# The shared expert's down product from f16 parts in three products, in three of four groups

## The chip, the cores and the metric

The kernel runs on one core of one Trainium2 chip. The metric is the device time of one execution in microseconds (us). Three executions of the kernel before took 223.04, 223.26 and 223.44 us, so the median is 223.26 us. Five engines work side by side and wait for each other through semaphores: TensorE (PE; its weight loads are PEld), VectorE (DVE), ScalarE (ACT), GpSimd (POOL) and SyncE (SP, which here only starts transfers). Each takes its own instructions strictly in the order in which they are written.

## The reference, cut to what matters

The input `x` holds 16 batches of 128 tokens with 128 values. It goes through a mixture of experts with a shared expert, a Mamba-2 block and a quantised feed-forward block. All weights and results are f32. The change touches the shared expert alone:

```python
for e in range(E):                       # 4 experts, of which a batch has 2 with a weight above zero
    h = jax.nn.gelu(context_c @ ew1[e] + eb1[e], approximate=True)
    y = h @ ew2[e] + eb2[e]
    out = out + w_be[:, e][:, None, None] * mask[e][None, :, None] * y
shared = jax.nn.gelu(context_c @ sw1 + sb1, approximate=True) @ sw2 + sb2   # sw1 128x512, sw2 512x128
return out + shared
```

`out + shared` is the input of the Mamba block. The feed-forward block, which comes last, scales each token by its root mean square and its largest value before it rounds it to 8 bits: this is the "quantisation" below.

## The kernel before, in words

The 16 batches are worked on in four groups `g` of four batches (`GB = 4`, `GT = 512` columns). Everything lies in the on-chip memory; only the inputs, the outputs and a small round trip of the decays (`dA_row` out, `dA_bc` back, started by SP) are transfers. Nothing is scheduled by a program: the order on each engine is the order of the calls in its block. The main loop `for g in range(NG)` stands in each engine's block, and in pass `g` three groups are on their way: `f = g - 1` in the feed-forward block, `g` in the Mamba block, and `e = g + 1` in the experts. Ahead of the loop stands a prologue, in which the experts of group 0 are worked on.

The shared expert of a group is made in these steps:

- `shared_up(g, c)` on PE, for four chunks `c` of the hidden width: f16 parts of `sw1` times f16 parts of `x`, three products each (`three`: first by first, first by rest, rest by first).
- `shared_gelu(g, c)` on ACT (L560): Gelu from PSUM into `hid_s`, f32, 128x512. `hid_s` has two buffers, for even and odd groups.
- `shared_down(g)` on PE (L1438): for each of the four batches and four chunks one f32 matmul of 128x128x128, `hid_s` by `down`, 16 in all, added up in `bank[3]`. Four small matmuls add the biases (L1443, from `w_mask_T`, which GpSimd makes in `bias_weights`, and `b2_parts`).
- `copy_shared(g)` on ACT (L581) takes `bank[3]` to `c_grp`, to which VectorE adds the routed experts (L957).

In pass `g`, PE calls `shared_down(g + 1)`; `shared_up(g + 2, c)` stands at the end of the pass, and so does `shared_gelu(g + 2, c)` on ACT. The next pass begins, on ACT, with `step_exp` (a table load at L606 and an exponential at L610), `step_log` and `decay_exp` (L618), which with VectorE's L1022 to L1039 make the decays `dA_all` of the group. PE needs them at `transpose_dA` (L1520), in the midst of the convolution products.

The same pass begins on GpSimd with `quant_power(g - 1, 0)` (L474 and L476), which gives `rr`, the root of the feed-forward block's first quantisation of group `g - 1`. VectorE waits for `rr` in `scales_in(g - 1, 0)` (L1157), and this stands between `step_sizes(g)` (L1017) and `step_sums(g)` (L1022) in its order:

```python
                step_sizes(g)
                if f >= 0:
                    scales_in(f, 0)
                step_sums(g)
                step_decays(g)
                if f >= 0:
                    round_1(f)
                decay_starts(g)
```

## Time and profile before

| | |
|---|---|
| median of three executions | 223.26 us |
| the profiled execution | 222.98 us, of which the span is 221.2 us and 1.78 us lie around it |
| PE matmul busy | 193.7 us (88%) |
| DVE busy | 164.8 us (75%) |
| ACT busy | 145.5 us (66%) |
| POOL busy | 57.7 us (26%) |
| chain that ended last | PE 50%, DVE 23%, ACT 14%, issue 6%, POOL 2% |

The span runs from the first to the last instruction of the profiled execution. The chain is followed back from the last instruction, at each step to what released it. "Issue" is time in which an engine waited for nothing that the profile shows. The granted TensorE clock was 0.967 of full speed over the span. An f32 matmul of 128x128 leaves two records in the trace, so the 16 matmuls of a group read as x32. The passes begin on ACT, by the table load of L606, at 41.44, 83.30, 124.88 and 165.07 us.

### The profile page before, as it was taken

What the parts mean: (1) busy time and instruction counts of PE and PEld (TensorE: products, weight loads), DVE (VectorE), ACT (ScalarE), POOL (GpSimd) and SP (SyncE); (2) the same over time, 40 slices, a digit from 0 to 9 for tenths busy, and PEclk for the clock granted to TensorE, in tenths of its full rate; (3) what the DMA queues carried; (4) which work ended last, traced back from release to release, by engine and by line L of the source; (5) the groups of instructions that cost most, each with busy time, mean ns of one, the idle gap of its engine ahead of it and who ended that gap; (6) DMA issues with size and microseconds to landing.
All of it is one profiled execution on the core that took longest, in us unless ns stands there. A gap on an engine that the chain in (4) does not pass through costs nothing.

```text
span 221.2 us, 5055 instructions
## 1 busy us (share of the span) xinstructions
PE 193.7 (88%) x1691; PEld 148.4 (67%) x1691; DVE 164.8 (75%) x422; ACT 145.5 (66%) x356; POOL 57.7 (26%) x98
## 2 busy tenths in 40 slices
PE   7958999899699989999999999899969989858544
PEld 3527998459579854788997449799854677723442
DVE  0998853474894247889996696999968876799972
ACT  2776695699536578999745789995356371598502
POOL 6605319643000322310231243020422000253100
PEclk9999999999999999999999999999997999996975
DMA  6996000014000000400000008000001000000002
GB/s 169 352 243 190 12 4 0 3 25 166 3 0 3 0 0 3 163 34 0 3 3 0 0 1 237 4 4 3 0 3 47 0 0 4 0 0 1 3 27 68
DMA packets 10248, 9.84 MB, mean 44 GB/s; under 512 B 2018, under 2 KB 8400, under 8 KB 9840
## 3 DMA queue, kind: packets, MB, share of 16 engines
q1 hardware_dynamic: 9564, 9.36, 13.8%
q8 instruction: 15, 0.25, 0.5%
q0 software_dynamic: 80, 0.14, 0.2%
q10 hardware_dynamic: 580, 0.02, 0.2%
q14 instruction: 9, 0.07, 0.1%
HBM read 8.44 MB, written 1.07 MB: 43 GB/s over the span
## 4 chain that ended last, share of the span: by engine, by line
PE 50%; DVE 23%; ACT 14%; issue 6%; POOL 2%; DVEq 0%; ACTq 0%
PE bank L1472 7%; PE bank L1414 5%; PE bank L1416 4%; PE bank L1415 4%; PE bank L1587 3%; PE bank L1438 3%; PE bank L1544 3%; DVE amax L1192 3%; PE bank L1546 3%; PE bank L1545 3%; DVE c_grp L957 2%; PE bank L1598 2%; ACT h_buf L692 2%; PE bank L1514 2%; DVE qk L1166 2%
## 5 line engine op out<-in xcount | busy, mean ns | idle before, releaser
L572 ACT ACTIVATE hid<-bank,slot_bias 128x128 f32<-128x128 f32 x128 | 36.4, 379 | 14.3 <-PE bank L1416 14.1
L1472 PE MATMUL bank<-down,hid 128*128 x256 | 35.3, 281 | 0.1
L1414 PE MATMUL bank<-x_hi,up_hi 128*128 128x128 f16 (+1 forms) x144 | 29.9, 238 | 3.8 <-DVE up_lo L843 2.7
L1472 PEld LDWEIGHTS bank<-down,hid 128*128 128x128 f32 x256 | 31.1, 192 | 0.5 <-issue 0.4
L1415 PE MATMUL bank<-x_lo,up_hi 128*128 128x128 f16 (+1 forms) x144 | 29.7, 237 | 0.0
L1416 PE MATMUL bank<-x_hi,up_lo 128*128 128x128 f16 (+1 forms) x144 | 29.7, 237 | 0.0
L1414 PEld LDWEIGHTS bank<-x_hi,up_hi 128*128 (+1 forms) x144 | 14.2, 99 | 7.5 <-issue 5.9
L462 POOL TENSOR_TENSOR y_r<-y_ms,minus_half 128x4 f32<-128x4 f32 (+1 forms) x5 | 5.3, 1061 | 50.8 <-DVE y_ms L1123 50.8
L1087 DVE TENSOR_TENSOR_SCAN mixer<-dA_bc,ident 128x512 f32<-128x512 f32 x12 | 14.0, 1207 | 3.9 <-DMA dA_bc<-dA_dram 3.9
L1057 DVE SCALAR_TENSOR_TENSOR xbc<-bank,conv_w_sb,xbc 128x508 f32<-128x508 f32 (+2 forms) x24 | 16.2, 728 | 0.6 <-ACT xbc L626 0.5
L1438 PE MATMUL bank<-down,hid_s 128*128 128x128 f32 x128 | 15.0, 276 | 0.8 <-ACT hid_s L560 0.8
L1438 PEld LDWEIGHTS bank<-down,hid_s 128*128 128x128 f32 x128 | 14.8, 192 | 1.0 <-issue 0.9
L1416 PEld LDWEIGHTS bank<-x_hi,up_lo 128*128 (+1 forms) x144 | 14.0, 98 | 1.9
L1415 PEld LDWEIGHTS bank<-x_lo,up_hi 128*128 (+1 forms) x144 | 14.1, 98 | 1.0
L474 POOL TENSOR_SCALAR ms<-ssq 128x4 f32<-128x4 f32 (+1 forms) x10 | 2.7, 268 | 42.7 <-ACT h_sq L699 25.5
L560 ACT ACTIVATE hid_s<-bank,cols 128x512 f32<-128x512 f32 x16 | 10.7, 693 | 3.5 <-PE bank L1416 3.5
L1544 PE MATMUL bank<-c_hi,in_hi 128*128 128x512 f16 (+3 forms) x32 | 12.3, 385 | 0.0
L1545 PE MATMUL bank<-c_lo,in_hi 128*128 128x512 f16 (+3 forms) x32 | 12.1, 379 | 0.0
L1546 PE MATMUL bank<-c_hi,in_lo 128*128 128x512 f16 (+3 forms) x32 | 12.1, 378 | 0.0
L1587 PE MATMUL bank<-mixer,x_dt 128*64 128x128 f32 x128 | 9.1, 279 | 2.1 <-DVE mixer L1094 2.1
L968 DVE SCALAR_TENSOR_TENSOR c_lo<-bank,c_hi 128x256 f16<-128x256 f32 x8 | 3.4, 422 | 10.1 <-ACT c_hi L585 10.1
L1187 DVE SCALAR_TENSOR_TENSOR h_buf<-bank,qk,b_sb 128x512 f32<-128x512 f32 x12 | 8.5, 745 | 3.1 <-PE bank L1674 3.1
(276 smaller groups left out, 489.1 us busy)
## 6 DMA issues: line engine op xcount, KB each, us to landing
dA_bc<-dA_dram SPq DMA_DIRECT2D x3, 1024.0 KB, 4.8
x_tok<-in_x SPq DMA_DIRECT2D x4, 256.0 KB, 4.4
up_nat<-in_L_cond_ew SPq DMA_DIRECT2D x2, 512.0 KB, 5.8
out_dram<-y_out SPq DMA_DIRECT2D x3, 256.0 KB, 2.3
w_nat<-in_L_ffn_w SPq DMA_DIRECT2D x2, 256.0 KB, 3.9
in_nat<-in_L_attn_in_proj_w SPq DMA_DIRECT2D x1, 384.0 KB
up_nat<-in_L_cond_sw SPq DMA_DIRECT2D x1, 256.0 KB, 5.2
down<-in_L_cond_sw SPq DMA_DIRECT2D x1, 256.0 KB, 6.7
```

The costliest lines, as they stand in the source:

```text
L572: ins = act.activation(hid[:, u % 4, at], bank[u % 2][:, at], ACT.Gelu_apprx_tanh, bias=slot_bias[:, b, k, c:c + 1], scale=1.0 / (XS * WS))
L1057: ins = v.scalar_tensor_tensor(out=acc, in0=raw, scalar=conv_w_sb[:, j, k:k + 1], in1=acc, op0=ALU.mult, op1=ALU.add)
L1087: v.tensor_tensor_scan(out=mixer[:, b, :], data0=decays, data1=ident4[:, :, :].rearrange("p h t -> p (h t)"), initial=0.0, op0=ALU.mult, o ...
L1414: mm(dst, w_hi, m_hi, start=True, stop=False)
L1415: mm(dst, w_hi, m_lo, start=False, stop=False)
L1416: return mm(dst, w_lo, m_hi, start=False, stop=True)
L1438: mm(bank[3][:, b * DM:(b + 1) * DM], hid_s[:, g % 2, c, b * L:(b + 1) * L], down[:, E * H + c * DM:E * H + (c + 1) * DM], start=(b + c == ...
L1472: ins = mm(dst, hid[:, u % 4, c * L:(c + 1) * L], down[:, bass.ds(e_at[u] + c * DM, DM)], start=(c == 0), stop=(c == HC - 1))
L1544: mm(dst[:, :, to], in_hi[:, w], hi[:, :, of], start=(k == 0), stop=False)
L1545: mm(dst[:, :, to], in_hi[:, w], lo[:, :, of], start=False, stop=False)
L1546: ins = mm(dst[:, :, to], in_lo[:, w], hi[:, :, of], start=False, stop=(k == KW - 1))
L1587: ins = mm(bank[4 + p][lo:lo + HD, at:at + L], x_dt[:, b, h * HD:(h + 1) * HD], mixer[:, b, h * L:(h + 1) * L], start=(g < LAST), stop=(g ...
```

## The change

The down product of groups 1, 2 and 3 is made from f16 parts, as the up product is. Group 0 keeps its f32 product.

- ACT, in the prologue: `down` of the shared expert is multiplied in place by 8 x 1024 (`down_scaled`), and later its first f16 part `down_hi` is written over the memory of `sw1`, which is no longer read then. VectorE makes the rest, `down_lo`, in one instruction of 128x512.
- ACT, at the end of the prologue for group 1 and at the end of passes 0 and 1 for groups 2 and 3: four more instructions of 128x512, `shared_first(g, c)`, f32 in, f16 out (`hs_hi` = 8 x `hid_s`).
- GpSimd, at the start of passes 0, 1 and 2, for the group `g + 1`: four times a pair, `shared_second`. The first of a pair multiplies `hid_s` by 8 in place (128x512, f32), the second takes `hs_hi` from it (`hs_lo`, f16). The second waits for the first. The eight stand ahead of `quant_power(g - 1, 0)`.
- PE: 48 f16 matmuls of 128x128 take the place of 16 f32 ones in each of three groups; `shared_down` waits for `hs_lo_ready` and, once, for `down_lo_ready`; in group 0 it waits for `down_scaled`.
- The biases are scaled to match: one instruction more on GpSimd (5x128) and one on VectorE (69x80), both small, in the prologue. `copy_shared` divides by the scale in the same instruction.
- `hid_s` has one buffer; `shared_gelu` of groups 2 and 3 waits until GpSimd has done with the chunk of the group before.

```diff
-        hid_s = sb("hid_s", [P, 2, HC, GT])
+        hid_s = sb("hid_s", [P, HC, GT])
+        hs_hi = sb("hs_hi", [P, HC, GT], f16)
+        hs_lo = sb("hs_lo", [P, HC, GT], f16)
+
+        down_hi = up_nat[:, E, 0:H // 2].bitcast(f16)
+        down_lo = up_nat[:, E, H // 2:H].bitcast(f16)
...
+            def shared_second(g, c):
+
+                pool.wait_ge(s["hs_hi_ready"], (g - 1) * HC + c + 1)
+                if g > 1:
+                    pool.wait_ge(s["down_s_done"], g)
+                order.link(pool.tensor_scalar(hid_s[:, c, :], hid_s[:, c, :], HS, None, ALU.mult))
+                pool.tensor_tensor(hs_lo[:, c, :], hid_s[:, c, :], hs_hi[:, c, :], ALU.subtract).then_inc(s["hs_lo_ready"], 1)
...
             for g in range(NG):
+                if g < LAST:
+                    for c in range(HC):
+                        shared_second(g + 1, c)
                 if g:
                     quant_power(g - 1, 0)
                 residual(g)
...
-                if g >= 2:
-                    act.wait_ge(s["down_s_done"], g - 1)
-                act.activation(hid_s[:, g % 2, c, :], shared_bank(g, c)[:, :], ACT.Gelu_apprx_tanh, bias=col(C_SB1 + c),
+                if g == 1:
+                    act.wait_ge(s["down_s_done"], 1)
+                elif g:
+                    act.wait_ge(s["hs_lo_ready"], (g - 2) * HC + c + 1)
+                act.activation(hid_s[:, c, :], shared_bank(g, c)[:, :], ACT.Gelu_apprx_tanh, bias=col(C_SB1 + c),
                                scale=1.0 / (XS * WS)).then_inc(s["gelu_s_done"], 1)
+
+            def shared_first(g, c):
+                act.wait_ge(s["gelu_s_done"], g * HC + c + 1)
+                if g > 1:
+                    act.wait_ge(s["down_s_done"], g)
+                act.activation(hs_hi[:, c, :], hid_s[:, c, :], ACT.Copy, scale=HS).then_inc(s["hs_hi_ready"], 1)
...
                 if c < 3:
                     x_first(c + 1)
+            act.wait_ge(s["down_s_in"], 16)
+            act.activation(down[:, E * H:], down[:, E * H:], ACT.Copy, scale=HS * DS).then_inc(s["down_scaled"], 1)
             slot_gelu(0, 0)
...
             magnitudes()
+            act.wait_ge(s["down_scaled"], 1)
+            act.wait_ge(s["up_lo_ready"], 1)
+            act.activation(down_hi, down[:, E * H:], ACT.Copy, scale=1.0 / HS).then_inc(s["down_hi_ready"], 1)
             slot_gelu(0, 4)
...
             shared_gelu(1, 3)
+            for c in range(HC):
+                shared_first(1, c)
...
                 if e < LAST:
                     shared_gelu(e + 1, 2)
                     shared_gelu(e + 1, 3)
+                    for c in range(HC):
+                        shared_first(e + 1, c)
...
             in_second(3)
+            dve.wait_ge(s["down_hi_ready"], 1)
+            v.scalar_tensor_tensor(out=down_lo, in0=down[:, E * H:], scalar=1.0 / HS, in1=down_hi,
+                                   op0=ALU.mult, op1=ALU.subtract).then_inc(s["down_lo_ready"], 1)
             add_slots(0, 0)
...
+                    pe.wait_ge(s["down_scaled"], 1)
+                if g:
+                    pe.wait_ge(s["hs_lo_ready"], g * HC)
+                    pe.wait_ge(s["down_lo_ready"], 1)
                 for b in range(GB):
+                    to = bank[3][:, b * DM:(b + 1) * DM]
                     for c in range(HC):
-                        mm(bank[3][:, b * DM:(b + 1) * DM], hid_s[:, g % 2, c, b * L:(b + 1) * L],
-                           down[:, E * H + c * DM:E * H + (c + 1) * DM], start=(b + c == 0), stop=False)
+                        at, w = slice(b * L, (b + 1) * L), slice(c * DM, (c + 1) * DM)
+                        if g:
+                            mm(to, hs_hi[:, c, at], down_hi[:, w], start=(b + c == 0), stop=False)
+                            mm(to, hs_hi[:, c, at], down_lo[:, w], start=False, stop=False)
+                            mm(to, hs_lo[:, c, at], down_hi[:, w], start=False, stop=False)
+                        else:
+                            mm(to, hid_s[:, c, at], down[:, E * H + c * DM:E * H + (c + 1) * DM], start=(b + c == 0), stop=False)
```

The order on GpSimd around the turn from pass 0 to pass 1, in the kernel before (line numbers are its own; L467 is `add_b2(0)`, L474 and L476 are `quant_power(0, 0)`, L433 is `residual(1)`, L425 is `bias_weights(2)`):

```order
L467 TENSOR_TENSOR res<-r_grp,b_sb 128x512 [waits r_grp_ready]
L474 TENSOR_SCALAR ms<-ssq 128x4 [waits ssq1]
L476 TENSOR_TENSOR rr<-ms,minus_half 128x4 [waits p_order]
L433 TENSOR_TENSOR res<-c_grp,x_tok 128x512 [waits dA_ready,y_added]
L425 TENSOR_TENSOR w_mask_T<-w_T,mask_T 69x512 [waits down_s_done]
```

The same place in the changed kernel, with its own line numbers (L443 and L444 are `shared_second(2, c)`, L490 and L492 are `quant_power(0, 0)`):

```order
L483 TENSOR_TENSOR res<-r_grp,b_sb 128x512 [waits r_grp_ready]
L443 TENSOR_SCALAR hid_s<-hid_s 128x512 [waits down_s_done,hs_hi_ready]
L444 TENSOR_TENSOR hs_lo<-hid_s,hs_hi 128x512 [waits p_order]
L443 TENSOR_SCALAR hid_s<-hid_s 128x512 [waits down_s_done,hs_hi_ready]
L444 TENSOR_TENSOR hs_lo<-hid_s,hs_hi 128x512 [waits p_order]
L443 TENSOR_SCALAR hid_s<-hid_s 128x512 [waits down_s_done,hs_hi_ready]
L444 TENSOR_TENSOR hs_lo<-hid_s,hs_hi 128x512 [waits p_order]
L443 TENSOR_SCALAR hid_s<-hid_s 128x512 [waits down_s_done,hs_hi_ready]
L444 TENSOR_TENSOR hs_lo<-hid_s,hs_hi 128x512 [waits p_order]
L490 TENSOR_SCALAR ms<-ssq 128x4 [waits ssq1]
L492 TENSOR_TENSOR rr<-ms,minus_half 128x4 [waits p_order]
L449 TENSOR_TENSOR res<-c_grp,x_tok 128x512 [waits dA_ready,y_added]
```

Eight instructions of 128x512 stand ahead of the two small ones that make `rr`. The first of them waits for `hs_hi_ready`, which ACT signals.

The order on ACT at the same turn, in the kernel before (L585 is `first_parts(1, 1)`, L560 `shared_gelu(2, 2)` and `shared_gelu(2, 3)`, L606 to L618 the decays of group 1):

```order
L585 ACTIVATE c_hi<-bank 128x256 [waits c_T_psum]
L560 ACTIVATE hid_s<-bank,cols 128x512 [waits down_s_done,up_s_done] x2
L606 ACT_TABLE_LOAD
L610 ACTIVATE dt_t<-dt_t 128x16 [waits dt_in]
L614 ACTIVATE dt_t<-dt_t 128x16 [waits dt_w]
L618 ACTIVATE dA_all<-dt_t 128x16 [waits dt_mul]
```

And in the changed kernel:

```order
L614 ACTIVATE c_hi<-bank 128x256 [waits c_T_psum]
L582 ACTIVATE hid_s<-bank,cols 128x512 [waits hs_lo_ready,up_s_done] x2
L589 ACTIVATE hs_hi<-hid_s 128x512 [waits down_s_done,gelu_s_done] x4
L635 ACT_TABLE_LOAD
L639 ACTIVATE dt_t<-dt_t 128x16 [waits dt_in]
L643 ACTIVATE dt_t<-dt_t 128x16 [waits dt_w]
```

The four first parts come between the last Gelu and the table load with which the decays begin.

## Rows read from the trace of the kernel before

**Rows 1.** Chain that ended last, in order of time: start, us, what.
```profile
52.59 3.57 PE bank L1438 x32
```

**Rows 2.** Timeline of PE: start, us, engine, line, operation [idle before <-releaser].
```profile
50.21 0.22 PE L1414 MATMUL bank<-x_hi,up_hi 128*128 128x128 f16 x1
...
51.49 0.22 PE L1416 MATMUL bank<-x_hi,up_lo 128*128 128x128 f16 x1
...
99.71 0.23 PE L1414 MATMUL bank<-x_hi,up_hi 128*128 128x128 f16 x1 [0.61 <-ACT hid L572]
```

**Rows 3.** Timeline of POOL and ACT at the start of pass 1.
```profile
80.42 0.25 POOL L474 TENSOR_SCALAR ms<-ssq 128x4 f32<-128x4 f32 x1 [5.08 <-ACT e_sq L676]
80.75 1.04 POOL L476 TENSOR_TENSOR rr<-ms,minus_half 128x4 f32<-128x4 f32 x1
...
82.02 1.26 ACT L560 ACTIVATE hid_s<-bank,cols 128x512 f32<-128x512 f32 x2
83.30 1.28 ACT L606 ACT_TABLE_LOAD   x1
```

**Rows 4.** Timeline of DVE and PE in pass 1.
```profile
83.71 0.15 DVE L1157 SCALAR_TENSOR_TENSOR qm<-rr,inv 128x4 f32<-128x4 f32 x1
84.84 0.17 DVE L1022 TENSOR_SCALAR dt_t<-dt_t 128x16 f32<-128x16 f32 x1 [0.97 <-ACT dt_t L610]
...
87.14 0.07 DVE L1039 MEMSET dA_all<- 1x16 f32 x1
...
87.53 0.27 PE L1520 MATMUL bank<-ident,dA_all 128*16 128x128 f32 x1
```

**Rows 5.** Groups by line and shape, POOL and ACT: us busy, mean ns.
```profile
L446 POOL TENSOR_SCALAR h_buf<-w_nat,wscale 128x512 f32<-128x512 f32 x2 | 1.4, 692 | 8.7 <-DVEq L993 8.7
L448 POOL TENSOR_SCALAR w_q<-h_buf 128x512 bf16<-128x512 f32 x2 | 3.0, 1495 | 0.2
L447 POOL TENSOR_SCALAR h_buf<-h_buf 128x512 f32<-128x512 f32 x2 | 3.9, 1932 | 0.2
L425 POOL TENSOR_TENSOR w_mask_T<-w_T,mask_T 69x512 f16<-69x512 f32 x4 | 4.1, 1036 | 1.9 <-DVEq L934 1.9
L433 POOL TENSOR_TENSOR res<-c_grp,x_tok 128x512 f32<-128x512 f32 x4 | 5.2, 1297 | 18.8 <-DVE dA_all L1039 18.8
L534 ACT ACTIVATE up_hi<-up_nat 128x512 f16<-128x512 f32 x5 | 2.9, 625 | 0.6 <-DMA up_nat<-in_L_cond_ew 0.6
```

**Rows 6.** Timeline of POOL in the prologue.
```profile
41.15 1.20 POOL L494 TENSOR_SCALAR D_diag<-ident,D_col 128x128 f32<-128x128 f32 x2
```

**Rows 7.** Timeline of DVE in pass 2.
```profile
126.42 0.17 DVE L1022 TENSOR_SCALAR dt_t<-dt_t 128x16 f32<-128x16 f32 x1 [0.66 <-ACT dt_t L610]
```

**Rows 8.** Chain that ended last: the same f16 matmuls of 512 columns at either clock.
```profile
166.11 0.45 PE bank L1414
...
169.12 0.22 PE bank L1545
```

**Rows 9.** Windows of PE alone: us, PE busy (x), granted clock, DMA share, GB/s.
```profile
166.00:167.00 1.00, 1.00 (x8) 0.50 0.00 0
```

**Rows 10.** Timeline of ACT, PE and DVE in pass 0.
```profile
41.44 1.28 ACT L606 ACT_TABLE_LOAD   x1
...
47.91 0.69 ACT L638 ACTIVATE xbc<-bank,cols 128x512 f32<-128x512 f32 x1 [0.31 <-PE bank L1546]
...
45.68 0.27 PE L1520 MATMUL bank<-ident,dA_all 128*16 128x128 f32 x1
...
52.95 1.22 DVE L1087 TENSOR_TENSOR_SCAN mixer<-dA_bc,ident 128x512 f32<-128x512 f32 x1 [3.71 <-DMA dA_bc<-dA_dram]
56.75 0.28 DVE L997 COPY uw<-bank 16x128 f32<-16x128 f32 x1 [0.28 <-PE bank L1800]
```

**Rows 11.** Timeline of ACT and PE in the prologue.
```profile
19.13 1.19 ACT L572 ACTIVATE hid<-bank,slot_bias 128x128 f32<-128x128 f32 x4
...
19.39 3.81 PE L1438 MATMUL bank<-down,hid_s 128*128 128x128 f32 x32 [0.77 <-ACT hid_s L560]
```

More of the change, by code:

```diff
@@ L61, in build @@
     XS, WS, CS, IS = 8.0, 1024.0, 8.0, 64.0
+    HS, DS = 8.0, 1024.0
+    BW, BS = 128.0, HS * DS / 128.0
     XC = JI
@@ L243, in build @@
             w_mask_T_ready up_hi_ready up_lo_ready u_psum u_ready uw_psum uw_ready
-            up_s_done gelu_s_done up_done gelu_done down_s_done down_done y_s_copied y_added res_ready
+            up_s_done gelu_s_done hs_hi_ready hs_lo_ready down_scaled down_hi_ready down_lo_ready up_done gelu_done down_s_done down_done y_s_copied y_added res_ready
             c_T_psum c_hi_ready c_lo_ready dt_psum dt_in dt_exp dt_w dt_ln dt_mul dA_ready dA_T_psum dA_row_ready dA_psum D_diag_ready
@@ L481, in _ @@
             for lo in (0, 32):
-                order.link(pool.tensor_copy(b2_parts[lo:lo + E + 1, :], b2_rows[lo:lo + E + 1, :]))
+                order.link(pool.tensor_scalar(b2_parts[lo:lo + E + 1, :], b2_rows[lo:lo + E + 1, :], BS, None, ALU.mult))
+            order.link(pool.tensor_scalar(b2_rows[64:NR, :], b2_rows[64:NR, :], BS, None, ALU.mult))
             order.link(pool.tensor_copy(b2_first[64:NR, :], b2_rows[64:NR, :]))
@@ L580, in copy_shared @@
                     act.wait_ge(s["res_ready"], g)
-                act.copy(c_grp[:, :, :].rearrange("p b d -> p (b d)"), bank[3][:, :]).then_inc(s["y_s_copied"], 1)
+                act.activation(c_grp[:, :, :].rearrange("p b d -> p (b d)"), bank[3][:, :], ACT.Copy, scale=1.0 / (HS * DS))\
+                    .then_inc(s["y_s_copied"], 1)
             def first_parts(g, p):
@@ L928, in _ @@
                                  ALU.mult))
+            link(v.tensor_scalar(w_own[:, :, :], w_own[:, :, :], BW, None, ALU.mult))
             link(v.tensor_reduce(w_row[:, :], w_own[:, :, :], AX.X, ALU.add))
```

## The prediction, on record before the kernel was run

> **What bounds the kernel now.** I read first the page's busy shares and the chain that ended last. PE is busy for 88% of the span and makes half of the chain, so work taken from it looks like time won. But the chain changes engines all the time, so the next question is which wait ends last where PE's saving falls. The chain has the 16 f32 matmuls of `shared_down(1)` as one piece of 3.57 us [rows 1]. For the same products in groups 2 and 3, the timeline of PE shows that after them it stood still for 0.61 us until ACT's Gelu of a slot was ready [rows 2]: there ACT is late, and PE's saving only lengthens that wait.
>
> Then I read the place at which the new GpSimd work enters. At the turn to pass 1, POOL makes `ms` and `rr` from 80.42 to 81.79, ACT ends its last Gelu at 83.28 and loads the table at 83.30 [rows 3]. VectorE uses `rr` at 83.71 without a wait, and goes on at 84.84 with L1022, which waited for ACT. The decays are ready at 87.14 + 0.07 = 87.21 and PE begins their transpose at 87.53, so PE has 0.32 us to spare against this chain [rows 4]. POOL's low share (26%) says nothing on this: what counts is that `rr` stands behind whatever is put ahead of it.
>
> **What PE saves.** The 24 f16 matmuls between 50.21 and 51.49 start every (51.49 - 50.21) / 23 = 0.056 us [rows 2]. 48 of them are 2.67 us against 3.57 [rows 1]: 0.90 us in each of three groups, 2.7 us at most.
>
> **What the new pairs on GpSimd take.** The first of a pair multiplies 128x512 in f32 by a constant. The trace has three instructions of this kind and size, at 0.69 (multiply and add), 1.50 (maximum, bf16 out) and 1.93 us (subtract and minimum, in place) [rows 5]. The only one that multiplies and does nothing else is of 128x128: two in 1.20 us, 0.60 each [rows 6]. With 0.25 us for 4 elements [rows 3] that is (0.60 - 0.25) / 124 = 2.8 ns an element and 1.68 us for 512. I take 1.6 us, between this and the 1.50, and keep 0.69 and 1.93 as ends. The Trainium skill ("GPSIMD Engine Reference", section 4.1, Engine selection) has one-input work roughly at line rate on GpSimd, and its section 3.1 measures 769 ns for a tight loop over 512 elements; by that the first of a pair would be 0.77 us, and the total, as an estimate, 2 x 4 x 0.83 = 6.6 us less. The 0.69 row agrees with it and the other three rows do not. The second of a pair, a subtraction of two tensors, lies between the f16 result of 69x512 (1.04) and the f32 sum of 128x512 (1.30) [rows 5]; I take 1.2. Between the two stands a wait of 0.08 us, as from `ms` to `rr` (80.67 to 80.75). A pair is 1.6 + 0.08 + 1.2 = 2.88 us, four are 11.5 us; the ends are 4 x (0.69 + 0.08 + 1.04) = 7.2 and 4 x (1.93 + 0.08 + 1.30) = 13.2.
>
> **Pass 1.** ACT makes the first parts from 83.28 on; one takes 0.63 us by the f16 copies of the same shape [rows 5], so POOL starts at about 84.0. It ends the pairs at 95.5, and `rr` comes 1.37 later, at 96.9. VectorE stands at L1157 all that time. Behind it in its order are `step_sums`, `step_decays`, `round_1` and `decay_starts`; behind PE's transpose are the rest of the convolution, the transpose of the quantised group, z and all else. L1157 runs at 96.95 and L1022 at 97.1 instead of 84.84: 12.3 us later. PE is 12.3 - 0.32 = 12.0 us later at its transpose. ACT's own four copies (4 x 0.6 = 2.4 us ahead of the table load) lie wholly within this stall, since VectorE asks ACT for the exponential only at 97.1; without the stall they would be up to 2.4 us themselves. Nothing can be caught up: what precedes the transpose on PE was on the chain already, and what follows waits for it.
>
> **PE's clock after the stall.** In the trace of before, the f16 matmuls of 512 columns took 0.45 us at 166.11 and were back at 0.22 from 169.12 on [rows 8]. The granted clock was 0.50 of full in between, 1.2 of 2.4 GHz [rows 9], after PE had waited much of the time before. These 3.0 us held 1.5 us of work. A stall of 12 us is longer than any idle stretch there, so I expect the lower clock when PE resumes, in dense convolution products that set the end. I take the same 1.5 us for each stall; no fall of the clock gives 0, twice such a stretch 3.0.
>
> **Pass 2** is the same: POOL starts 0.7 us after ACT's 124.86, and L1022 moves from 126.42 [rows 7] to 138.7, 12.3 us; 12.0 for PE, and 1.5 for the clock. The saving of `shared_down` (0.90 each) I count as nothing in both, by the wait on ACT behind it [rows 2].
>
> **Pass 0** has no `rr` to be late. Here ACT's four copies count: the table load moves from 41.44 by 2.3 to 43.8, the decays with it. PE's transpose (45.68) is then 1.3 us late, and ACT's second silu (47.91, after 0.31 of waiting) 2.3 - 0.3 = 2.0 [rows 10]. PE's z product follows from it. The pairs begin when POOL has ended L494 at 42.35 [rows 6] and end at 53.9; `shared_down(1)` would start at 52.4 + 2.0 = 54.4, so they are just in time; at the long end (55.6) it would wait 1.2 us. Does PE's saving of 0.90 show here? VectorE's scans wait for the broadcast decays until 52.95, which come 2.3 us later with the rest; VectorE was idle only 0.28 us before the condition's copy at 56.75 [rows 10], so it is late by 2.3 - 0.28 = 2.0 itself, and the saving is hidden. I take 2.0; counted in full it would be 1.1.
>
> **Prologue.** `down_scaled` on ACT runs between the fourth Gelu and the Gelus of slot 0 (19.13), and PE's `shared_down(0)` at 19.39 had waited for the fourth Gelu [rows 11]. It starts at 19.13 + 0.63 + 0.08 = 19.84 instead: 0.45 us. `down_hi` on ACT, `down_lo` on VectorE (one instruction of 128x512 each, some 0.6 us) and the two small scalings lie beside PE's dense slot work between 24 and 36 us; I count 0 for them. If that cover failed, they would be up to 0.6 us.
>
> **Sum.** 0.45 + 2.0 + 2 x (12.0 + 1.5) = 29.5 us. The profiled execution took 222.98 us, so 252.5; it was 0.28 below the median of three, so 252.8 for the median. A difference of 0.2% (0.45 us) is about what a measurement of this kernel can tell from none.
>
> **The rivals.**
> *A cheap multiplication.* If a multiplication alone runs like the multiply and add of 0.69 us, four pairs are 4 x (0.69 + 0.08 + 1.2) = 7.9 us, and each stall 3.6 us shorter: 223.26 + 29.5 - 7.3 = 245.5 us. For it speaks that this row is the one with a multiplication in it; against it that L494, a bare multiplication, took 0.60 us for a quarter of the elements. Chance 0.14. (The Trainium skill's "GPSIMD Engine Reference", section 4.1, is on this side.)
> *Dear pairs or a long half clock.* With 1.93 and 1.30 each stall is 13.2 - 11.5 = 1.7 longer, and with twice the stretch at 1.2 GHz 1.5 more: 252.8 + 2 x 3.2 + 0.3 in pass 0 = 259.5. For it speaks the in-place f32 row of 1.93; against it that this one does two operations. Between this end and the forecast I see 0.2.
> *Only ACT's part counts.* The stall does not arise, because `rr` isn't what VectorE is late for: the pairs would end by 84.84 less 1.6, which needs them before their own inputs (84.0). Then ACT's 2.3 us in each pass remain: 0.45 + 3 x 2.0 gives 229.7. Chance 0.02.
> *Faster.* PE's down product decides in all three groups: 3 x 0.90 less the 0.45 of the prologue gives 223.26 - 2.25 = 221.0. For it speaks that PE is 88% busy and has this product on its chain [rows 1]. It would need four pairs in under the 0.8 us from 84.0 to 84.84, from which point on each further microsecond on POOL is one of the pass. The cheapest row makes them 7.2. Chance 0.01.
> The forecast itself has 0.63, with its own spread of 249 to 256.
>
> **How the numbers follow.** The range takes in the cheap multiplication and the dear pairs, without the last bit of the long clock: 245 to 259. Faster by over 0.2%: 0.01; within 0.2%: 0.01; slower: 0.98.
>
> **What would show each step.** In the changed kernel's waits, VectorE's L1157 (of another number there) waits for POOL's `rr` twice, over 9 us each; the pairs stand gapless on POOL ahead of `ms`, with 1.5 to 1.7 and 1.1 to 1.3 us; PE is idle by about 12 us ahead of the transpose of the decays in passes 1 and 2, and by 1.3 us in pass 0; the granted clock falls to 0.5 in or behind these gaps and the convolution's matmuls behind them take 0.43 us for some 3 us; ACT's table load follows the last Gelu by 2.4 us; PE's 48 products take 2.7 us. It is wrong if VectorE doesn't stand at L1157, if a pair takes under 2 us, or if the gap on PE is much shorter than four pairs.

## The result and the profile after

The changed kernel took 256.45 us (median of four executions, 256.30 to 259.12), the kernel before 223.15 us beside it (222.65 to 223.44). The ratio is 1.153, 95% interval 1.147 to 1.158. The forecast was 252.8 us, range 245 to 259. Executions of one kernel differ by 2 to 4 us (the kernel before ran between 221.6 and 225.5 us over 23 of them), so the parts below are read inside one profiled execution and not from totals.

The profiled execution took 256.52 us against 222.98, 33.5 us more. The head of its page, and two lines of its chain:

```profile
span 254.8 us, 5217 instructions
PE 200.6 (79%) x1739; PEld 151.9 (60%) x1739; DVE 169.0 (66%) x424; ACT 152.8 (60%) x370; POOL 91.1 (36%) x123
...
PE 41%; DVE 21%; ACT 14%; POOL 10%; issue 6%; DMA 2%; DVEq 0%; ACTq 0%; POOLq 0%
PE bank L1524 9%; POOL hid_s L443 5%; PE bank L1639 4%; POOL hs_lo L444 4%; PE bank L1456 3%; DVE amax L1231 3%; PE bank L1458 3%; PE bank L1457 3%; PE bank L1650 2%; DMA dA_bc<-dA_dram 2%; DVE mixer L1126 2%; ACT hid_s L582 2%; DVE c_grp L
```

POOL went from 2% of the chain to 10%, nearly all of it by the two new lines L443 and L444, though POOL is busy only 36% of the span. Its new groups (us busy, mean ns of one):

```profile
L443 POOL TENSOR_SCALAR hid_s<-hid_s 128x512 f32<-128x512 f32 x12 | 17.9, 1495 | 17.8 <-ACT hs_hi L589 16.9
L444 POOL TENSOR_TENSOR hs_lo<-hid_s,hs_hi 128x512 f16<-128x512 f32 x12 | 13.9, 1156 | 1.0
```

The waits of the same execution (waited in total, times, longest):

```profile
DVE qm L1196 <- POOL rr L492: 24.6, 2, 12.7
PE bank L1572 <- DVE dA_all L1078: 23.6, 3, 11.3
```

That is the forecast's mechanism: VectorE waits twice for `rr`, PE three times for the decays. In the timeline of pass 1, POOL, ACT, DVE and PE in turn, one sees how the wait is handed on:

```profile
90.78 1.50 POOL L443 TENSOR_SCALAR hid_s<-hid_s 128x512 f32<-128x512 f32 x1 [8.55 <-ACT hs_hi L589]
92.36 1.16 POOL L444 TENSOR_TENSOR hs_lo<-hid_s,hs_hi 128x512 f16<-128x512 f32 x1
93.60 1.49 POOL L443 TENSOR_SCALAR hid_s<-hid_s 128x512 f32<-128x512 f32 x1
...
102.34 1.04 POOL L492 TENSOR_TENSOR rr<-ms,minus_half 128x4 f32<-128x4 f32 x1
...
90.06 2.19 ACT L589 ACTIVATE hs_hi<-hid_s 128x512 f16<-128x512 f32 x4
92.27 1.28 ACT L635 ACT_TABLE_LOAD   x1
...
103.42 0.16 DVE L1196 SCALAR_TENSOR_TENSOR qm<-rr,inv 128x4 f32<-128x4 f32 x1 [12.72 <-POOL rr L492]
103.50 0.17 DVE L1061 TENSOR_SCALAR dt_t<-dt_t 128x16 f32<-128x16 f32 x1
...
105.94 0.38 PE L1572 MATMUL bank<-ident,dA_all 128*16 128x128 f32 x1 [11.34 <-DVE dA_all L1078]
```

Pairs follow each other every 93.60 - 90.78 = 2.82 us. In the kernel before `rr` was ready before VectorE came for it [rows 3, 4]. Now DVE stands 12.72 us for it and PE 11.34.

**Where each microsecond went.** To compare the kernels part by part I mark each pass at the same instruction, the start of VectorE's second `c_lo` of the group. "Last" is the part from the fourth mark to the end of the span. The first row here is the kernel before:

```profile
82.15 0.42 DVE L968 SCALAR_TENSOR_TENSOR c_lo<-bank,c_hi 128x256 f16<-128x256 f32 x1 [0.95 <-ACT c_hi L585]
```

and this the changed one:

```profile
89.05 0.42 DVE L1007 SCALAR_TENSOR_TENSOR c_lo<-bank,c_hi 128x256 f16<-128x256 f32 x1 [0.95 <-ACT c_hi L614]
```

The marks are 40.30, 82.15, 123.74, 165.08 in the kernel before and 41.46, 89.05, 145.93, 200.30 in the changed one. Differences of marks, up to the end of the span, in us:

| | to the first mark | pass 0 | pass 1 | pass 2 | last |
|---|---|---|---|---|---|
| before | 40.30 | 41.85 | 41.59 | 41.34 | 56.12 |
| after | 41.46 | 47.59 | 56.88 | 54.37 | 54.50 |
| difference | +1.16 | +5.74 | +15.29 | +13.03 | -1.62 |
| forecast | +0.45 | +2.0 | +13.5 | +13.5 | 0 |

A second point in each pass tells a delay of the decays from what comes behind it: PE's transpose of the decays. In the kernel before it starts 5.38 us behind the mark in all three passes (87.53 - 82.15 in pass 1). In the changed one it starts 6.58, 16.89 and 16.78 us behind it, so 1.20, 11.51 and 11.40 us of the differences lie ahead of it and the rest behind.

The differences add up to 33.6. The two stalled passes were forecast within 1.8 us; pass 0 was not: it cost nearly three times its term. The experiments below had to show why, and whether ACT's copies, POOL's pairs and PE's products have the parts that the forecast gave them.

### The profile page after: what moved, and what is told of

It is laid out like the page before. It is cut to its first block, busy times and chain, and to the rows that moved or that the text cites. A ratio compares the mean times of both kernels' runs of the same rounds, so it can differ in the third digit from the quotient of the medians.

```text
span 254.8 us, 5217 instructions
## 1 busy us (share of the span) xinstructions
PE 200.6 (79%) x1739; PEld 151.9 (60%) x1739; DVE 169.0 (66%) x424; ACT 152.8 (60%) x370; POOL 91.1 (36%) x123
## 4 chain that ended last, share of the span: by engine, by line
PE 41%; DVE 21%; ACT 14%; POOL 10%; issue 6%; DMA 2%; DVEq 0%; ACTq 0%; POOLq 0%
PE bank L1524 9%; POOL hid_s L443 5%; PE bank L1639 4%; POOL hs_lo L444 4%; PE bank L1456 3%; DVE amax L1231 3%; PE bank L1458 3%; PE bank L1457 3%; PE bank L1650 2%; DMA dA_bc<-dA_dram 2%; DVE mixer L1126 2%; ACT hid_s L582 2%; DVE c_grp L996 2%; PE bank L1596 2%; PE bank L1597 2%
## 5 line engine op out<-in xcount | busy, mean ns | idle before, releaser
L1524 PE MATMUL bank<-down,hid 128*128 x256 | 37.2, 291 | 0.1
L1456 PE MATMUL bank<-x_hi,up_hi 128*128 128x128 f16 (+1 forms) x144 | 31.6, 246 | 5.3 <-DVE up_lo L881 2.7
L1524 PEld LDWEIGHTS bank<-down,hid 128*128 128x128 f32 x256 | 32.8, 200 | 0.9 <-issue 0.7
L1458 PE MATMUL bank<-x_hi,up_lo 128*128 128x128 f16 (+1 forms) x144 | 31.4, 245 | 0.0
L1457 PE MATMUL bank<-x_lo,up_hi 128*128 128x128 f16 (+1 forms) x144 | 31.4, 245 | 0.0
L443 POOL TENSOR_SCALAR hid_s<-hid_s 128x512 f32<-128x512 f32 x12 | 17.9, 1495 | 17.8 <-ACT hs_hi L589 16.9
L1196 DVE SCALAR_TENSOR_TENSOR qm<-rr,inv 128x4 f32<-128x4 f32 (+1 forms) x10 | 2.6, 264 | 24.8 <-POOL rr L492 24.6
L1126 DVE TENSOR_TENSOR_SCAN mixer<-dA_bc,ident 128x512 f32<-128x512 f32 x12 | 16.4, 1403 | 3.6 <-DMA dA_bc<-dA_dram 3.6
L490 POOL TENSOR_SCALAR ms<-ssq 128x4 f32<-128x4 f32 (+1 forms) x10 | 2.9, 293 | 32.8 <-ACT h_sq L728 25.5
L444 POOL TENSOR_TENSOR hs_lo<-hid_s,hs_hi 128x512 f16<-128x512 f32 x12 | 13.9, 1156 | 1.0
L1597 PE MATMUL bank<-c_lo,in_hi 128*128 128x512 f16 (+3 forms) x32 | 13.6, 424 | 0.0
```

The source lines that it names most:

```text
L443: order.link(pool.tensor_scalar(hid_s[:, c, :], hid_s[:, c, :], HS, None, ALU.mult))
L444: pool.tensor_tensor(hs_lo[:, c, :], hid_s[:, c, :], hs_hi[:, c, :], ALU.subtract).then_inc(s["hs_lo_ready"], 1)
L1126: v.tensor_tensor_scan(out=mixer[:, b, :], data0=decays, data1=ident4[:, :, :].rearrange("p h t -> p (h t)"), initial=0.0, op0=ALU.mult, o ...
L1456: mm(dst, w_hi, m_hi, start=True, stop=False)
L1457: mm(dst, w_hi, m_lo, start=False, stop=False)
L1458: return mm(dst, w_lo, m_hi, start=False, stop=True)
```

## The experiments

Each profiled execution is read by the same marks. The column of medians holds 4 to 12 executions, the other columns one. A fall of PE's granted clock can lie in any column, and is named below where a reading rests on it.

| kernel | median us | to first mark | pass 0 | pass 1 | pass 2 | last |
|---|---|---|---|---|---|---|
| e1, PE's products alone | 224.02 | 40.73 | 41.36 | 41.59 | 42.12 | 56.1 |
| e2, no POOL pairs | 232.44 | 44.18 | 44.41 | 43.41 | 43.15 | 56.15 |
| e3, `rr` ahead of the pairs | 238.04 | 41.45 | 47.81 | 46.50 | 44.65 | 54.5 |
| e4, PE kept at work in the stalls | 255.6 | 43.55 | 47.49 | 53.08 | 53.63 | 56.15 |
| e5, no multiplication | 240.84 | 41.37 | 44.59 | 48.56 | 47.43 | 56.25 |
| e6, before, product by D beside the scan | 223.98 | 40.62 | 43.17 | 41.60 | 41.56 | 54.45 |
| e7, after, product by D behind the scans | 256.44 | 43.53 | 44.62 | 55.11 | 54.59 | 56.05 |
| e8, no multiplication, all moved | 227.16 | 40.78 | 43.17 | 42.63 | 42.90 | 56.1 |
| e9, e8 without the subtractions | 224.48 | 42.98 | 42.10 | 41.94 | 40.99 | 56.0 |
| e10, e8 with later subtractions | 223.83 | 41.79 | 41.51 | 41.93 | 41.00 | 54.5 |

**e1: is PE's saving hidden?** The kernel before, with 48 f16 products in place of the 16 f32 ones in groups 1 to 3 (on f16 tiles that are there already, so the values are not the reference's). Apart from that only ACT's copy of the result takes a scale.

```diff
-    mm(bank[3][:, b * DM:(b + 1) * DM], hid_s[:, g % 2, c, b * L:(b + 1) * L], down[...], ...)
+    mm(to, x_hi[:, at], up_hi[:, w], start=(b + c == 0), stop=False)
+    mm(to, x_hi[:, at], up_lo[:, w], start=False, stop=False)
+    mm(to, x_lo[:, at], up_hi[:, w], start=False, stop=False)
```

> The kernel before, with PE's part of the change alone: in groups 1 to 3 the 16 f32 products are 48 f16 ones, of tiles that lie ready (the parts of x and of sw1 stand for the hidden values and the down weights, so the shared expert's down product is another one; no new work on ACT, GpSimd or VectorE). If PE's saving is hidden behind ACT and VectorE, as the prediction has it: 222.5 to 223.4 us. If PE's product decides the passes: 223.2 - 2.7 = 220.5 us.

224.02 us, ratio to the kernel before 1.003 (0.998 to 1.008): above the 223.4 expected at most, and far from the rival's 220.5. Pass 1 took 41.59, to the hundredth what it took before, and pass 0 0.49 less. Pass 2 took 0.78 more, with a granted clock of 0.66 from 142 to 147 us, where the kernel before has full clock. The wait behind the products shows where the saving went, in the timeline of PE:

```profile
99.63 0.23 PE L1415 MATMUL bank<-x_hi,up_hi 128*128 128x128 f16 x1 [1.49 <-ACT hid L572]
```

In the kernel before this wait was 0.61 [rows 2]; it is 0.88 longer, which is the 0.90 saved. The saving is real on PE and worth nothing to pass 1.

**e2: what do ACT's copies cost by themselves?** The changed kernel without the pairs on POOL; the third product takes the first parts instead of the rests.

```diff
-                if g < LAST:
-                    for c in range(HC):
-                        shared_second(g + 1, c)
```

> The changed kernel without GpSimd's eight instructions a group (the rests are left out, the third product takes the first part again). My theory, that rr behind the pairs is the stall: both stalls of 11.3 us and all falls of the clock behind them go, ACT's copies remain. 223.2 + 1.2 (prologue) + 3 x 2.0 = 230.4 us, 229 to 232, and VectorE's wait for rr is gone. Rival, that the f16 parts on ACT and the added PE waits cost most of it: above 240 us.

232.44 us, ratio 1.035 (1.025 to 1.045), 0.4 above the range expected; its first mark came 3.88 us late. VectorE no longer waits for `rr`. The three passes are 2.56, 1.82 and 1.81 us over before: that is what four copies ahead of ACT's table load cost once no stall covers them. In passes 1 and 2 all of it lies ahead of the decays' transpose (1.82 and 1.83). In pass 0 VectorE's first scan starts 2.05 later behind the mark than before; the other 0.5 came behind it, where the granted clock was 0.50 from 67 to 70 us. So both parts of the change are dear, but they share their cost in passes 1 and 2.

**e3: is it the order alone?** The pairs behind `quant_power(g - 1, 0)`.

```diff
+                if g:
+                    quant_power(g - 1, 0)
                 if g < LAST:
                     for c in range(HC):
                         shared_second(g + 1, c)
-                if g:
-                    quant_power(g - 1, 0)
```

> The changed kernel with all its work; on GpSimd only the two small instructions of rr (quant_power(g-1, 0)) come ahead of the four pairs instead of behind them. My theory: the wait of VectorE for rr is 0 in passes 1 and 2; what is left is the prologue (1.2), pass 0 as it is (5.7) and 2.0 us of ACT in each of passes 1 and 2, with up to 1.9 us in each where the times_D product on GpSimd now falls on VectorE's scans: 234 to 238 us. Rival, that the amount of GpSimd work and its contention with VectorE is what costs, not its place: above 248 us.

238.04 us, ratio 1.064 (1.051 to 1.077): 18 us back by two instructions in another order. But pass 1 is 4.9 over before where e2 has 1.8. PE waited 3.16 us at the decays. The timelines of POOL, DVE and PE in that kernel show why:

```profile
94.02 0.43 DVE L1061 TENSOR_SCALAR dt_t<-dt_t 128x16 f32<-128x16 f32 x1 [3.04 <-ACT dt_t L639]
95.31 2.12 DVE L1211 TENSOR_SCALAR q_f<-e_grp,qm 128x128 f32<-128x128 f32 x4
...
95.39 1.21 POOL L444 TENSOR_TENSOR hs_lo<-hid_s,hs_hi 128x512 f16<-128x512 f32 x1
96.68 1.67 POOL L443 TENSOR_SCALAR hid_s<-hid_s 128x512 f32<-128x512 f32 x1
...
97.97 0.28 PE L1572 MATMUL bank<-ident,dA_all 128*16 128x128 f32 x1 [3.16 <-DVE dA_all L1078]
```

L1061 took 0.43 us where it takes 0.17 in the changed kernel, and four instructions of L1211 took 2.12, which take 0.87 in the changed kernel (at 104.53 us, with none of POOL's pairs beside them). Here they ran beside POOL's pairs. That is a second effect, which the forecast did not have. The two together are 1.51 us longer; with the 1.82 of e2 they make 3.33, by which PE's transpose is late in pass 1. In pass 2 it is 3.34 late, and that is the whole of the pass's 3.31. The other 1.6 us of pass 1 came behind the transpose, where the granted clock was 0.59 from 98 to 101 us.

**e4: what does the lower clock cost?** The changed kernel with 100 bf16 products of 256 columns into an unused part of a bank, on PE ahead of the decays' transpose in passes 1 and 2.

```diff
+                if g:
+                    pe.wait_ge(s["dt_in"], g + 1)
+                    for _ in range(100):
+                        mm(bank[3][:, 256:512], identb[:, :], w1_qT[:, 0:256], start=True, stop=True)
                 transpose_dA(g)
```

> The changed kernel; in passes 1 and 2 PE runs 100 bf16 matmuls of 256 columns (about 10.7 us at the full clock) into an unused part of a bank while it would stand still ahead of the transpose of the decays. The stall stays as long. If the lower clock behind the stalls is on the path: 256.4 - 2.8 (pass 1) - 1.75 (pass 2) = 251.9 us, granted clock 1.00 through both. If it is hidden: 256.4 us. If the matmuls outlast the stall it ends later instead.

251.19 to 256.24 us, median 255.58, where 251.9 was expected if the clock is on the path: only the shortest of the four executions agrees. Windows of the changed kernel first (us; PE, PEld, DVE, ACT, POOL busy; granted clock; DMA share; GB/s):

```profile
98.00:105.00 7.00, 0.00 (x0) 0.00 (x0) 1.34 (x9) 0.57 (x3) 5.05 (x5) 0.50 0.00 0
105.00:110.00 5.00, 4.06 (x11) 1.54 (x12) 4.89 (x14) 2.99 (x4) 2.30 (x2) 0.50 0.02 5
...
122.00:125.00 3.00, 3.00 (x20) 2.77 (x22) 3.00 (x4) 2.91 (x11) 0.00 (x0) 0.50 0.00 0
```

and of e4:

```profile
98.00:105.00 7.00, 7.00 (x67) 6.28 (x65) 0.00 (x0) 0.00 (x0) 6.50 (x7) 1.00 0.01 2
105.00:110.00 5.00, 4.59 (x34) 3.02 (x33) 4.25 (x18) 3.56 (x6) 2.36 (x3) 1.00 0.01 3
```

With PE at work the clock stays at full through the whole of pass 1, and the pass takes 53.08 instead of 56.88: 3.8 us. What is left over the kernel before, 11.49, is the delay of the transpose (11.51 in the changed kernel). The 3.8 us are more than the 2.8 that the half clock behind the stall cost, because the changed kernel's clock falls a second time in that pass, from 122 to 125 us. Pass 2 gained only 0.7, as the clock fell later in that pass instead (0.72 in the window from 174 to 180). The profiled total moved little because the first mark came 2.1 us later (43.55) and the last part took 1.65 more. So the clock's part is shown for pass 1, in one execution; for pass 2 the run leaves it open.

**e5: how much is the multiplication?** With `HS` at 1 it is not needed.

```diff
-    HS, DS = 8.0, 1024.0
+    HS, DS = 1.0, 8192.0
...
-                order.link(pool.tensor_scalar(hid_s[:, c, :], hid_s[:, c, :], HS, None, ALU.mult))
```

> The changed kernel with the hidden values' scale at 1 instead of 8 (the down weights' is 8192 instead of 1024), so the first instruction of each pair on GpSimd isn't needed and is left out; everything else stays in place. My theory: each of the two stalls is shorter by 4 x (1.49 + 0.08) = 6.3 us, from 11.3 to 5.0; in pass 0 GpSimd is through with the big product times_D before VectorE's first scan, so the scan is back at 1.2 us (-2.4) and PE's clock doesn't fall there (up to -2.6). 256.4 - 12.6 - 5.0 = 238.8 us, down to 235 if the clock doesn't fall in the shorter stalls. Rival, that the stall comes from the wait and not from the time of the pairs: above 250 us.

240.84 us, ratio 1.080 (1.073 to 1.087), 2 us above the expected 238.8: 15.6 us less than the changed kernel by twelve instructions fewer, eight of them in the stalls. The timeline of its pass 1:

```profile
87.68 4.50 POOL L443 TENSOR_TENSOR hs_lo<-hid_s,hs_hi 128x512 f16<-128x512 f32 x4 [8.53 <-ACT hs_hi L588]
...
93.68 0.16 DVE L1195 SCALAR_TENSOR_TENSOR qm<-rr,inv 128x4 f32<-128x4 f32 x1 [6.07 <-POOL rr L491]
```

VectorE's wait fell from 12.72 to 6.07, by 6.65; four multiplications and the four gaps between them and the subtractions are 4 x (1.50 + 0.08) = 6.3. The length of the stall follows POOL's queue almost one to one. In pass 0 3.0 us were won as well, with no `rr` there: two scans took 2.34 us, as before, and were no longer caught (next).

**e6 and e7: why was pass 0 so dear?** In the changed kernel's pass 0, DVE and POOL:

```profile
56.28 4.70 DVE L1126 TENSOR_TENSOR_SCAN mixer<-dA_bc,ident 128x512 f32<-128x512 f32 x2 [3.64 <-DMA dA_bc<-dA_dram]
...
55.90 1.04 POOL L433 TENSOR_TENSOR w_mask_T<-w_T,mask_T 69x512 f16<-69x512 f32 x1
56.90 1.90 POOL L473 TENSOR_TENSOR xD<-xbc,D_col 128x1024 f32<-128x1024 f32 x1
...
65.44 1.97 PE L1639 MATMUL bank<-mixer,x_dt 128*64 128x128 f32 x16 [4.32 <-DVE mixer L1133]
```

Two scans took 4.70 us; the first alone 3.59, where one takes 1.22 [rows 10]. POOL's pairs had pushed the bias and the product by D (L473) to where the scans run. The first scan was issued at 56.28, and POOL was busy without a gap until 58.80; 58.80 + 1.22 = 60.02 is close to the scan's end at 56.28 + 3.59 = 59.87. PE then waited 4.32 us for the scans' results, against 1.67 in the kernel before.

e6 puts the same meeting into the kernel before: `times_D(0)` waits until the scans can start.

```diff
                     pool.wait_ge(s["out_ready"], 1)
+                    pool.wait_ge(s["dA_in"], 16)
```

> The kernel before; in pass 0 GpSimd's times_D (two inputs in the on-chip memory, 128x1024) waits for the broadcast decays, so that it begins with VectorE's first scan instead of ending before it. Nobody waits for it until 10 us later. If GpSimd's product blocks the scan: the first scan takes 1.2 + 1.9 = 3.1 us, and the time is 223.1 + 1.9 = 225.0 us, up to 2.6 more where PE's clock falls. If the long scan in the changed kernel had another cause: 1.2 us and 223.1 us.

223.98 us, ratio 1.002 (0.998 to 1.006): no difference in the total that the spread lets through, and not the 225.0 expected of a blocked scan. In its timeline the meeting is there:

```profile
52.66 3.99 DVE L1088 TENSOR_TENSOR_SCAN mixer<-dA_bc,ident 128x512 f32<-128x512 f32 x2 [3.11 <-DMA dA_bc<-dA_dram]
52.73 2.85 POOL L458 TENSOR_TENSOR xD<-xbc,D_col 128x1024 f32<-128x1024 f32 x1 [5.42 <-DMA dA_bc<-dA_dram]
```

The scans rose from 2.34 to 3.99 and the product by D from 1.89 to 2.85. Here the scan came first by 0.07 us, took its usual time (the second starts at 53.80), and POOL lost 0.96; then POOL had its turn and the second scan took 2.85. Pass 0 grew by 1.32 us, with a granted clock of 0.50 from 61 to 64 us. The profiled execution had no fall of the clock in the last part (54.45 against 56.12), which hides it there; whether the same hides it in the median is not shown.

e7 takes the meeting out of the changed kernel: `times_D(0)` waits for the two scans.

```diff
                     pool.wait_ge(s["out_ready"], 1)
+                    pool.wait_ge(s["scan_done"], 2)
```

> The changed kernel; in pass 0 times_D on GpSimd waits until VectorE has done two scans. All else stays, the stalls of passes 1 and 2 too. If times_D beside the scan is what my sum for pass 0 missed: 2.4 us of the scan and up to 2.6 us of PE's lower clock behind it go: 251.5 us, 251 to 254. If not: 256.4 us.

Its scans took 2.46 us and pass 0 44.62 instead of 47.59: 2.97 us back, to within 0.2 of e2, which has none of the pairs. The total, 256.44 (254.26 to 257.34), did not move, where 251.5 was expected. In the profiled execution the first mark came 2.07 us later than in the changed kernel and the last part took 1.55 more, with falls of the clock in both. So the gain rests on pass 0 alone, but not on one run: the three kernels whose scans were caught took 47.59, 47.81 (e3) and 47.49 (e4) there, the three whose scans were not 44.41 (e2), 44.59 (e5) and 44.62. Pass 0's 5.74 us are the blocked scan, with the half clock behind it, with 3.0, and 2.6 to 2.8 for the rest, mostly ACT's copies.

**e8, e9 and e10: is that all?** If ACT's copies ahead of the table load, POOL's queue ahead of `rr`, the multiplication, and the meetings are the whole cost, a kernel that places them elsewhere must be back at 223 us. e8 drops the multiplication, spreads POOL's subtractions, puts two of ACT's four copies beside the Gelus and two behind its logarithm and silu, and moves the scaling of `down` and its parts away from the prologue's chain.

```diff
                 if g < LAST:
-                    for c in range(HC):
-                        shared_second(g + 1, c)
+                    shared_second(g + 1, 0)
                 if g:
                     quant_power(g - 1, 0)
+                if g < LAST:
+                    shared_second(g + 1, 1)
+                    shared_second(g + 1, 2)
                 residual(g)
...
+                shared_second(g + 1, 3)
...
                 step_log(g)
+                if g < LAST:
+                    shared_first(e, 2)
...
                 silu_bc(g, 0)
+                if g < LAST:
+                    shared_first(e, 3)
```

> The changed kernel with all of its products, without the multiplication, and each addition put where its engine was idle: rr ahead of three of the four rests; ACT's first parts 0 and 1 behind their Gelus, 2 between the logarithm and the last exponential of the decays, 3 between the two silus; the scaling of the down weights and their parts in idle time of ACT and VectorE in the prologue. Theory: what is left of the change is its saving on PE, of which the run with PE's part alone showed 0.5 us in pass 0 and none in pass 1: 222.5 to 224 us, no difference that can be told. Rival, that GpSimd's subtractions beside VectorE cost by themselves: above 226 us.

227.16 us, ratio 1.017 (1.011 to 1.022): not the 222.5 to 224 of the theory, but on the rival's side of 226. Every pass is still 1.0 to 1.6 over before, and PE's transpose of the decays is 0.87, 0.69 and 0.69 us late; pass 2 has a granted clock of 0.57 from 146 to 150 us besides. In its timeline of pass 1:

```profile
87.65 1.16 POOL L443 TENSOR_TENSOR hs_lo<-hid_s,hs_hi 128x512 f16<-128x512 f32 x1 [2.94 <-ACT hs_hi L593]
87.67 1.81 DVE L1217 TENSOR_SCALAR q_f<-e_grp,qm 128x128 f32<-128x128 f32 x4
...
90.02 0.28 PE L1578 MATMUL bank<-ident,dA_all 128*16 128x128 f32 x1 [0.53 <-DVE dA_all L1084]
```

The four `q_f` took 1.81 us; beside a subtraction of 1.16 us they are about 0.94 longer. In its pass 0 two steps on `dt` took 1.08 us each where they take 0.17 and 0.18. Is that the rest? e9 leaves the subtractions out, all else as e8 (the third product takes the first parts, and what waited for the rests waits for them):

```diff
-                if g < LAST:
-                    shared_second(g + 1, 0)
...
-                if g < LAST:
-                    shared_second(g + 1, 1)
-                    shared_second(g + 1, 2)
...
-                shared_second(g + 1, 3)
```

> The same kernel as the one with no multiplication and every addition moved into idle time (227.16 us), but GpSimd's subtractions are left out: the third product takes the first parts in place of the rests, so the values are not the reference's. Theory (what was left there, 1.04 to 1.56 us in each pass, is VectorE's small steps made longer by the subtractions beside them): VectorE's steps on dt take 0.17 and 0.18 us again in pass 0 and the four additions of pass 1 take 0.87; each pass is within 0.3 us of before's 41.85, 41.59 and 41.34, the time 222.5 to 224.0. Rival (ScalarE's copies still cost, wherever they stand): each pass stays 1.0 to 1.5 us above before, time 226 to 227.5 with the small steps short.

224.48 us, ratio 1.0005 (0.996 to 1.005), passes at +0.25, +0.35 and -0.35. PE's transpose is at 5.38, 5.39 and 5.38 us behind the mark, as before, and the steps on `dt` of pass 0 take 0.17 again. So the subtractions were what made the decays late in e8, and ACT's copies do not delay them where they stand now. The median is just above the expected 224.0; the profiled execution had its first mark 2.68 us late, with a granted clock of 0.50 from 18 to 24 us.

e10 keeps the subtractions and moves them to where VectorE reads PSUM, behind the residual:

```diff
                 if g < LAST:
                     shared_second(g + 1, 0)
                 if g:
                     quant_power(g - 1, 0)
-                if g < LAST:
-                    shared_second(g + 1, 1)
-                    shared_second(g + 1, 2)
+                if g:
+                    shared_second(g + 1, 1) if g < LAST else None
                 residual(g)
...
-                shared_second(g + 1, 3)
+                for c in range(2 if g else 1, HC):
+                    shared_second(g + 1, c)
```

> The same kernel with every addition moved (227.16 us), its subtractions complete, but placed once more: one stays ahead of the residual in pass 0 and two in passes 1 and 2, the others follow the residual, where VectorE reads its inputs from PSUM (the taps of the convolution). Theory (only a subtraction beside an instruction of VectorE that has both inputs in SBUF costs): the step on dt in pass 0 that took 1.08 us twice takes 0.2 for at least one of the two, pass 0 falls by 0.7 to 1.5 us, passes 1 and 2 stay as they are within 0.3: 225.3 to 226.7 us. Rival (the subtractions cost wherever they stand, through the order of GpSimd's other steps: the product by D comes later and meets the scan): pass 0 stays at 43.2 or rises, the scan's pair takes over 3.0 us, time 227 to 229.

223.83 us, ratio 1.0032 (1.0004 to 1.0059), passes at -0.34, +0.34 and -0.34: better than I expected (225.3 to 226.7), as all three passes came back, not pass 0 alone. With the third subtraction moved behind the residual too, `q_f` takes 0.86 us again in pass 1, and the transpose is on time in all three passes (5.38, 5.38, 5.39). Its timeline of pass 0, POOL and DVE:

```profile
47.70 3.40 POOL L443 TENSOR_TENSOR hs_lo<-hid_s,hs_hi 128x512 f16<-128x512 f32 x3
...
45.03 0.17 DVE L1070 SCALAR_TENSOR_TENSOR dt_t<-dt_t 128x16 f32<-128x16 f32 x1
...
48.32 2.66 DVE L1102 SCALAR_TENSOR_TENSOR xbc<-bank,conv_w_sb,xbc 128x504 f32<-128x504 f32 x4
54.37 2.43 DVE L1132 TENSOR_TENSOR_SCAN mixer<-dA_bc,ident 128x512 f32<-128x512 f32 x2 [3.39 <-DMA dA_bc<-dA_dram]
```

Three subtractions lie beside four taps of the convolution, which take one input from PSUM (`bank`), and neither is longer for it: 3.40 / 3 = 1.13 us, and 2.66 / 4 = 0.67 for a tap. The whole of the changed computation now costs 0.3% (0.04% to 0.6%), and brings nothing, as e1 had suggested. No version that I ran beats the kernel before.

## Why the prediction was right, and where it missed

The mechanism, the place and the size of the main loss were as forecast; the sum was 3.65 us short of the median. That it was not further off was partly luck: the terms were 5.8 us short together, and the last part, 1.62 us shorter by a clock that did not fall there, took some of it back. Step by step:

- **PE's saving hidden**: right. e1 shows no gain in the total, and in pass 1 the wait on ACT took up 0.88 of the 0.90 us.
- **The pair**: 2.82 us against 2.88. The multiplication took 1.50 (forecast 1.6), the subtraction 1.16 (1.2). The cheap multiplication, the rival at 245.5, is out: L443 took the time of the kernel before's L448, not the 0.69 of L446 [rows 5]. The Trainium skill ("GPSIMD Engine Reference") has one-input work roughly at line rate on GpSimd (section 4.1, Engine selection) and a tight loop over 512 elements at 769 ns (section 3.1); 1.50 us is twice that, and here the measurement decides.
- **The stalls**: 12.0 us forecast for PE; its transpose was 11.51 and 11.40 late, with 11.34 and 11.23 of idle time ahead of it. Right.
- **Clock in the stalls**: 1.5 each was too small in pass 1. The granted clock was at 0.50 when PE resumed at 105.94, and the f16 matmuls of 512 columns started every 0.43 us until 111.62, 5.7 us of half speed with 2.8 us lost. The clock fell again from 122 to 125 us, which the forecast did not have at all. Both falls together cost 3.8, by e4. In pass 2 it was 162.71 to 166.2, about 1.75 lost. The term was mis-sized in pass 1 because it was taken from a single fall in the kernel before [rows 8]. A longer wait alone doesn't explain the difference: behind 11.34, 11.23 and, in e7, 11.32 us of idle time PE worked at half clock for 5.7, 3.5 and 4.1 us. What sets this stretch stays open.
- **Pass 0**: 2.0 forecast, 5.74 measured; this is the step that failed. ACT's copies were sized about right at the scans (2.05 us late in e2, 2.17 in the changed kernel), and what followed made 2.6 of it in e2. The larger part, 3.0 us, was missing altogether: the forecast asked only whether the pairs end in time for `shared_down(1)`, and not what the POOL instructions queued behind them would then run beside. The biases and the product by D ended up on the scans (e6, e7).
- **ACT's copies in passes 1 and 2 hidden by the stall**: as forecast; e2 shows the 1.8 us that appear when the stall goes.
- **Prologue**: 0.45 forecast for `down_scaled`, and 0 for the rest. PE's down product of group 0 started at 20.09 instead of 19.39, 0.70 later, 0.14 of which stood already ahead of `down_scaled` on ACT. By the first mark it was 1.16. Behind it `down_hi` takes 0.65 us of ACT at 30.57 among the Gelus that PE's slots wait for, and the next Gelus start 1.22 late instead of 0.70. That cover failed, and the price stated for it (0.6) was about right. The clock may have a part in it: e6, whose prologue is unchanged, had its first mark 0.32 late, with the same granted clock of 0.57 from 16 to 20 us (1.00 before).
- **Last part**: 0 forecast, -1.62 measured, and not by the change's work: the kernel before has a fall of the clock there [rows 9], the changed kernel has not. e3, e6 and e10 also came without it (54.5), the others with it (56.1).

**The hint that was there.** The blocking could have been read before the run. One tile's summary in the kernel before (durations min, median, max in ns):

```profile
L1166 DVE TENSOR_SCALAR qk<-qs,wmean x10: 228/228/1274, 87.3 to 214.3; 128x4 f32<-128x4 f32 x6, 128x2 f32<-128x2 f32 x4
```

and the odd one out in its timeline, DVE beside POOL:

```profile
115.81 1.27 POOL L467 TENSOR_TENSOR res<-r_grp,b_sb 128x512 f32<-128x512 f32 x1 [1.29 <-DVE r_grp L1134]
115.84 1.27 DVE L1166 TENSOR_SCALAR qk<-qs,wmean 128x4 f32<-128x4 f32 x1
```

An instruction on four elements took 1.27 us, and ended within 0.03 us of the POOL instruction beside it. A maximum far from the median can be the mark of a blocked instruction.

## What to carry to other kernels

Before work is put on an engine with a low busy share, look at what stands behind it in that engine's order, and who waits for that. Two tiny instructions stood behind eight long ones here: passes 1 and 2 took 24.7 us longer than without the eight (e2), and the order alone was worth 18 (e3). Then move the whole queue in thought, and ask what each of its instructions will run beside: here work on GpSimd was free next to VectorE's reads of PSUM, the memory that PE writes to, and blocked VectorE's steps within SBUF, where the tensors lie otherwise. And check first that the engine that is relieved is waited for: here it was not, so that even the version with every addition out of the way only came back to where it started.

## What the runs showed of the hardware that I had not expected

- **GpSimd and VectorE block each other, and not by a little.** A scan of 1.22 us took 3.59 with POOL's two-input instructions beside it, steps of 128x16 took 1.08 instead of 0.17, and POOL's product by D took 2.85 instead of 1.89 when the scan was first. Taps with one input in PSUM took 0.67 each beside three subtractions (e10), as in the kernel before. The Trainium skill ("SBUF — State Buffer", Who interferes with whom) has a VectorE instruction with two SBUF inputs contend with a GpSimd instruction that reads SBUF, and the one that starts first keep the shared pair for its whole length. The traces agree: in the changed kernel POOL was first and the scan waited, in e6 the scan was first by 0.07 us and POOL was 0.96 longer. Steps that read a single tensor in SBUF were held up too: the four of `q_f` took 2.12 us in e3 instead of 0.87, and `qk` 1.27 instead of 0.23.
- **A stall costs more than its length.** After 11.3 us of idle time PE worked at 1.2 GHz for 5.7 us more (4.1 in e7), and e4 won 3.8 us in that pass by giving PE something to do.
- **The clock can fall in the prologue.** In the profiled execution of e10 the granted clock was 0.64 in the window from 14 to 20 us and 0.79 from 20 to 26, in the kernel before 1.00 in both. Most of the kernels profiled here have such a fall between 15 and 26 us, e6 with an unchanged prologue among them. Why the kernel before and e5 have none stays open.
